# One embedding kernel, one core: the expert stage's down weights are fetched from ScalarE's queue when the router's stage opens

## The chip, the core and the metric

The kernel runs on 1 core of one Trainium2 chip. What is measured is device time in microseconds (us) of one execution. Before the change the median of 3 runs is 677.76 us (677.23 to 678.54).

The core has five engines with instruction streams of their own: TensorE (PE; its weight loads are shown as PEld), VectorE (DVE), ScalarE (ACT), GpSimd (POOL) and SyncE (SP). They wait for each other through semaphores. SyncE, ScalarE and GpSimd can issue DMAs, each on a queue of its own (q1, q10 and q0 in the profile), and 16 DMA engines move the data of all queues.

## The reference

16 images and 16 texts go through five steps:

```python
img = tokens_of_patches(x)            # 16 x 49 x 192: layer norm and projection
txt = associative_memory(x_txt)       # 16 x 128 x 192: gather, norm, update of traces
h   = concat(img, txt)                # 16 x 177 tokens of 192
h   = h + ttt_attention(h)            # test-time-training layer, 12 heads
xn  = layernorm(h)
h   = h + xn_normed + top2_moe(xn)    # router: 192 -> 8 experts, the best 2 of them;
                                      # expert: silu(x @ w1[e]) @ w2[e], 192 -> 768 -> 192
```

The last line is only a sketch: what matters here is that a router chooses two of eight experts for each token, and that the second matrix of the experts, `w2` (8 x 768 x 192 in float32, 4608 KB), is needed only when the first expert's hidden layer is done.

## The kernel before

The kernel is written engine by engine, in blocks. A block is one stage; at its end all engines meet, and then begin the next one. The stages are the front (patches and texts), the attention, the router (`route_stage`) and the experts (`expert_stage`).

The tokens lie in `h` as 8 pairs of images (`PAIRS`), 3 tiles of 128 rows to a pair. **The router's stage** has two halves.

The first half is a loop over the 8 pairs. ScalarE takes two square roots for the norms of all tiles (L1276, L1278), waits for VectorE (`ln_ready`) and for the three loads of the stage (`w_in` at 48, which is 16 for each load), and then normalises pair after pair into `xu` (`normalise`, L1286), two pairs ahead. VectorE scales the result into `xs` and adds it to `h` (`second_norm`, L1348 to L1351). TensorE turns `xs` (L1495, L1496), ScalarE takes the turned tile through `fgb` (`take_x`, L1295, L1296), and TensorE makes the logits. `xs` and `xu` have two buffers each. The buffer `xs[:, u]` is stored in DRAM in `table`, from where the experts will gather rows, so VectorE may write pair t there only when the store of pair t - 2 has landed (`tabled`).

The second half works on all tokens at once: VectorE finds the two best experts, TensorE ranks the tokens, VectorE gives each token a place in 52 slots of 128 rows, and TensorE places the row numbers with matmuls on one-hot matrices (`fill`, L1534). Then come the experts, 52 slots one after the other: rows are gathered from `table`, multiplied by the first weights, taken through silu, multiplied by `down_w` (L1737) and added to the output.

**SyncE's queue in the router's stage** has this order: three small loads (the router's weights `rt_hi`, `rt_lo`, and `fgb`, scale and shift of the norm; L1218 to L1220); for each pair one store of `xs` to the table (L1224) and four of `h` to the output (L1229, L1230), each behind the semaphore of the engine that makes the data; then the one load of `down_w` (L1231), which nothing on SyncE holds but the order of the queue; then the waits for the stores.

```python
                sp.dma_start(rt_hi[:], router[0:P]).then_inc(w_in, 16)
                sp.dma_start(rt_lo[0:LO], router[P:DM]).then_inc(w_in, 16)
                sp.dma_start(fgb[:].rearrange("p a b -> p (a b)"), ffn_gb).then_inc(w_in, 16)
```

`down_w` has 128 partitions with 36 KB each. It lies in memory that the attention has left free by then. TensorE waits for it (`experts_in` at 16) at the opening of the expert stage, behind five matmuls that only keep it busy (L1694).

Of the kernel before, what the change touches and what calls it, by code (L numbers as in the profile page):

```python
# [28 lines left out]
EXP, FF = 8, 768  # L29
FC = FF // P  # L30
# [11 lines left out]
def early_fusion(nc: bass.Bass, win, w5, gb5, tok_b, ids, ids_next, link, wte, txt_gb, wprojT, wvalT, woutT,  # L42
# [24 lines left out]
    def late(t, k):  # L67

        return not isinstance(t, int) or t >= k

    whole = ExitStack()
    with whole:
# [1088 lines left out]
        def route_stage(ctx):  # L1161
# [40 lines left out]
            def schedule(eng, before, step):  # L1202

                before()
                step(0, 0)
                step(1, 1)
                with eng.Fori(1, PAIRS // 2 - 1) as i:
                    step(i * 2, 0)
                    step(i * 2 + 1, 1)
                step(PAIRS - 2, 0)  # L1210
                step(PAIRS - 1, 1)

            def more(t, k):
                return not isinstance(t, int) or t + k < PAIRS

            @block.sync
            def _(sp):
# [3 lines that stand above are left out]
                for t in range(PAIRS):  # L1221
                    sp.wait_ge(xs_ready, t + 1)

                    sp.dma_start(table[3 * t * P:3 * t * P + N3].rearrange("(k p) d -> p k d", p=P), xs[:, t % 2]).then_inc(tabled[t % 2], 16)  # L1224

                    sp.wait_ge(res_ready, t + 1)
                    for j in range(2):
                        r = (2 * t + j) * TOKENS
                        sp.dma_start(acc[r:r + PATCHES], h[64 * j:64 * j + PATCHES, 3 * t]).then_inc(summed, 16)  # L1229
                        sp.dma_start(acc[r + PATCHES:r + TOKENS], h[:, 3 * t + 1 + j]).then_inc(summed, 16)  # L1230
                sp.dma_start(down_w[:], fw2.rearrange("p (e c d) -> p e c d", e=EXP, c=FC)).then_inc(experts_in, 16)  # L1231
                sp.wait_ge(tabled[0], 8 * PAIRS)
                sp.wait_ge(tabled[1], 8 * PAIRS)
                sp.wait_ge(summed, 16 * 4 * PAIRS)
# [38 lines left out]

            @block.scalar
            def _(act):
                nc.scalar.activation(r1[:], h_mv[:, :, 1], ACT.Sqrt, bias=eps5[:]).then_inc(std1, 1)  # L1276
                act.wait_ge(v2_ready, 1)
                nc.scalar.activation(r2[:], r2[:], ACT.Sqrt, bias=eps5[:]).then_inc(std2, 1)  # L1278
                act.wait_ge(ln_ready, 1)
                act.wait_ge(w_in, 48)  # L1280

                def normalise(t, u):
                    if late(t, 2):
                        act.wait_ge(res_ready, t - 1)
                    for k in range(3):
                        last = nc.scalar.activation(xu[:, u, k], h[:, ds(t * 3 + k, 1)].rearrange("p a d -> p (a d)"), ACT.Identity,  # L1286
                                                    bias=shift[:, ds(t * 3 + k, 1)], scale=r1[:, ds(t * 3 + k, 1)])
                    last.then_inc(xu_ready, 1)

                def take_x(t, u):  # L1290
                    act.wait_ge(xT_ps, t + 1)
                    if late(t, 2):
                        act.wait_ge(logit_ps, t - 1)
                    c = 1024 * u
                    nc.scalar.activation(ft_hi[:, u], psb[:, c:c + N3], ACT.Identity, bias=fgb[:, 1, 0:1], scale=fgb[:, 0, 0:1])  # L1295
                    nc.scalar.activation(ft_lo[0:LO, u], psb[0:LO, c + 512:c + 512 + N3], ACT.Identity, bias=fgb[0:LO, 1, 1:2],  # L1296
                                         scale=fgb[0:LO, 0, 1:2]).then_inc(xT_ready, 1)

                def before():
                    normalise(0, 0)  # L1300
                    normalise(1, 1)

                def step(t, u):
                    take_x(t, u)
                    if more(t, 2):
                        normalise(t + 2, u)
                schedule(act, before, step)
                act.wait_ge(gap_ready, 1)
                nc.scalar.activation(gap[:], gap[:], ACT.Exp).then_inc(exp_ready, 1)

                def gates_of(t, u):

                    act.wait_ge(one_hot, t + 1)

                    if late(t, BUF):
                        act.wait_ge(placed, t + 1 - BUF)
                    for n in range(3):
                        last = nc.scalar.activation(of_slot[:, u, 0, n, 1], in_slot[:, u, 0, n], ACT.Identity, bias=zeros[:, 0:1],
                                                    scale=gate[:, 0, ds(t * 3 + n, 1)])
                    last.then_inc(gate_ready, 1)  # L1320
                for t in range(PAIRS):
                    gates_of(t, t % BUF)
# [445 lines left out]
        experts_in = sem("experts_in")  # L1768
# [31 lines left out]
        down_w = whole.enter_context(nc.sbuf_tensor("down_w", [P, EXP, FC, DM], f32))  # L1800
# [103 lines left out]
```

## Time and profile before

| what | us |
|---|---|
| median of 3 runs (lowest, highest) | 677.76 (677.23, 678.54) |
| the profiled execution | 675.91 |
| its span in the trace | 674.1 |
| TensorE busy in the span | 610.9 (91%) |
| VectorE busy | 407.1 (60%) |
| ScalarE busy | 226.2 (34%) |
| GpSimd busy | 251.7 (37%) |
| router's stage, first DMA issue to the next stage's first matmul | 327.65 to 392.70 |
| expert stage, to the end | 392.70 to 674.1 |

The profile is one execution, and its times count from the start of the span. Its mean granted TensorE clock is 0.972 of full speed (2.4 GHz). Busy shares are means over stages that have different limits, so a change in one stage is read from that stage's own rows: a group of rows has one view each, and a row of the timeline gives the start, the duration, the engine, the line of the kernel and the instruction, and in brackets the idle time before it with what ended that. A DMA's row on an engine's queue (SPq, ACTq) is the issue alone; the time to landing stands apart.

### The profile page before, as it was taken

What the parts mean: (1) busy time and instruction counts of PE and PEld (TensorE: products, weight loads), DVE (VectorE), ACT (ScalarE), POOL (GpSimd) and SP (SyncE); (2) the same over time, 40 slices, a digit from 0 to 9 for tenths busy, and PEclk for the clock granted to TensorE, in tenths of its full rate; (3) what the DMA queues carried; (4) which work ended last, traced back from release to release, by engine and by line L of the source; (5) the groups of instructions that cost most, each with busy time, mean ns of one, the idle gap of its engine ahead of it and who ended that gap; (6) DMA issues with size and microseconds to landing.
All of it is one profiled execution on the core that took longest, in us unless ns stands there. A gap on an engine that the chain in (4) does not pass through costs nothing. (4 is left out here: it accounts for less than half of the span.)

```text
span 674.1 us, 12274 instructions
## 1 busy us (share of the span) xinstructions
PE 610.9 (91%) x3368; PEld 496.3 (74%) x3369; DVE 407.1 (60%) x1126; ACT 226.2 (34%) x496; POOL 251.7 (37%) x261
## 2 busy tenths in 40 slices
PE   6799899999899999998797679999999999999993
PEld 2355577976687887865484559988889989989883
DVE  3486768570879888885567924554554554554551
ACT  1224332033545454540381523223323322323320
POOL 6511342016777300000100723545545545545542
PEclk9999999998999999999896889999999999999998
DMA  6996000003222000000167001222222222222210
GB/s 152 220 234 175 24 1 1 1 21 104 77 88 71 23 1 0 0 1 0 49 218 286 1 24 22 37 41 35 41 41 35 35 39 35 41 41 35 40 23 0
DMA packets 28650, 39.00 MB, mean 58 GB/s; under 512 B 6443, under 2 KB 24703, under 8 KB 28495
## 3 DMA queue, kind: packets, MB, share of 16 engines
q1 hardware_dynamic: 17310, 26.04, 13.6%
q0 software_dynamic: 10752, 11.08, 10.2%
q10 hardware_dynamic: 560, 1.55, 0.9%
q8 instruction: 14, 0.23, 0.2%
q14 instruction: 14, 0.11, 0.1%
HBM read 28.07 MB, written 9.76 MB: 56 GB/s over the span
## 5 line engine op out<-in xcount | busy, mean ns | idle before, releaser
L1592 POOL DMA_INDIRECT out_h<-exp_ys,exp_into x52 | 82.8, 1592 | 119.5 <-DVE exp_ys L1673 115.0
L1737 PE MATMUL ps<-down_w,exp_hT 128*128 x624 | 113.3, 331 | 1.6 <-DVE exp_hT L1662 1.1
L1737 PEld LDWEIGHTS ps<-down_w,exp_hT 128*128 128x128 f32 x624 | 100.0, 190 | 6.5 <-issue 4.0
L1626 ACT ACTIVATE exp_hs<-ps 128x768 f32<-128x768 f32 x52 | 42.2, 811 | 181.6 <-PE ps L1718 181.6
L1649 DVE COPY exp_meta<-exp_xs 128x1 f32<-128x1 f32 x52 | 8.0, 154 | 122.7 <-ACT exp_xg L1619 122.7
L1718 PE MATMUL ps<-all_room,exp_xA_hi 128*128 x208 | 58.5, 362 | 7.2 <-DVE exp_xB L1656 5.1
L1583 POOL DMA_INDIRECT exp_xs<-table,exp_row x52 | 51.5, 990 | 25.0 <-issue 15.4
L1718 PE MATMUL ps<-all_room,exp_xB 128*128 x208 | 53.3, 337 | 0.0
L1662 DVE COPY exp_hT<-ps 128x768 f32<-128x768 f32 x52 | 49.3, 949 | 2.9 <-PE ps L1728 2.8
L1718 PEld LDWEIGHTS ps<-all_room,exp_xA_hi 128*128 128x128 f32 x208 | 35.0, 187 | 18.9 <-issue 18.6
L1728 PE MATMUL ps<-all_ident,exp_hs 128*128 128x128 f32 x312 | 42.6, 273 | 0.9 <-ACT exp_hs L1626 0.9
L1728 PEld LDWEIGHTS ps<-all_ident,exp_hs 128*128 128x128 f32 x312 | 37.3, 141 | 2.3 <-ACT exp_hs L1626 1.2
L1718 PEld LDWEIGHTS ps<-all_room,exp_xB 128*128 128x128 f32 x208 | 37.6, 188 | 0.0
L1238 POOL MEMSET route_rt_lo<- 64x8 f32 x1 | 0.1, 99 | 100.2 <-POOLq L1798 100.2
L1048 PE MATMUL ps<-att_wall_hi,ttt_xt_hi 128*128 128x192 f32 (+1 forms) x144 | 35.9, 330 | 0.7 <-ACT ttt_xt_lo L774 0.7
L1049 PE MATMUL ps<-att_wall_lo,ttt_xt_lo 65*128 65x192 f32 (+1 forms) x144 | 35.6, 328 | 0.0
L1718 PE MATMUL ps<-all_room,exp_xA_lo 128*128 x104 | 35.0, 336 | 0.0
L1618 ACT ACTIVATE exp_xg<-ps,all_fgb 128x128 f32<-128x128 f32 x52 | 23.5, 453 | 12.7 <-PE ps L1706 12.7
L1048 PEld LDWEIGHTS ps<-att_wall_hi,ttt_xt_hi 128*128 128x128 f32 x144 | 24.8, 189 | 2.1 <-ACT ttt_xt_lo L774 1.5
L211 POOL TENSOR_TENSOR front_xm<-front_xb,early_mask 128x193 f32<-128x193 f32 x16 | 9.2, 574 | 45.5 <-PE ps L578 39.0
L1673 DVE TENSOR_SCALAR exp_ys<-ps,all_slot_gate 128x192 f32<-128x192 f32 x52 | 21.7, 418 | 7.0 <-PE ps L1737 5.4
L1049 PEld LDWEIGHTS ps<-att_wall_lo,ttt_xt_lo 65*128 65x128 f32 x144 | 25.6, 189 | 0.0
(372 smaller groups left out, 1340.4 us busy)
## 6 DMA issues: line engine op xcount, KB each, us to landing
down_w<-in_fw SPq DMA_DIRECT2D x1, 4608.0 KB, 14.8
all_room<-in_win SPq DMA_DIRECT2D x8, 480.0 KB, 31.8
all_room<-in_w SPq DMA_DIRECT2D x5, 720.0 KB, 15.9
ttt_up<-in_fw SPq DMA_DIRECT2D x16, 192.0 KB, 2.4
ttt_up<-in_fw SPq DMA_DIRECT2D x32, 96.0 KB, 2.6
table<-route_xs SPq DMA_DIRECT2D x8, 289.5 KB, 3.1
out_h<-all_h SPq DMA_DIRECT2D x16, 96.0 KB
front_later<-early_tok ACTq DMA_DIRECT2D x4, 378.0 KB
```

The source lines that it names most:

```text
L211: nc.gpsimd.tensor_tensor(xm[:, u], xb[:, u], mask[:, b:b + 1].to_broadcast([P, DM + 1]), MUL).then_inc(masked_out, 1)
L1048: nc.tensor.matmul(ps[:, slot, 0:n], xt_hi[:, u, tile_cols(k)], wall_hi[:, c], start=True, stop=False)
L1049: return nc.tensor.matmul(ps[:, slot, 0:n], xt_lo[:, u, tile_cols(k)], wall_lo[:, c], start=False, stop=True)
L1583: pool.indirect_dma_start(out=xs[:, u], out_offset=None, in_=table, in_offset=bass.IndirectOffsetOnAxis(ap=row[:, u:u + 1], axis=0)).then_ ...
L1592: pool.indirect_dma_start(out=acc, out_offset=bass.IndirectOffsetOnAxis(ap=into[:, u:u + 1], axis=0), in_=ys[:, u], in_offset=None, comput ...
L1618: nc.scalar.activation(xg[:, u, 0], psb[:, XC:XC + P], ACT.Identity, bias=fgb[:, 1, 0:1], scale=fgb[:, 0, 0:1])
L1626: nc.scalar.activation(hs[:, u].rearrange("p (b f) -> p b f", b=2), psb[:, 1024 * u:1024 * u + 1024].rearrange("p (b f) -> p b f", b=2)[:, ...
L1662: nc.vector.tensor_copy(hT[:, u].rearrange("p (b c) n -> p b (c n)", b=2), psb[:, HTC:HTC + 1024].rearrange("p (b f) -> p b f", b=2)[:, :, ...
L1673: nc.vector.tensor_scalar(ys[:, u], psb[:, YC:YC + DM], slot_gate[:, ds(s, 1)], None, MUL).then_inc(y_ready, 1)
L1718: last = nc.tensor.matmul(psb[:, o:o + HALF], x, w[:, ds(e * FF + HALF * b, HALF)], start=(n == 0), stop=(n == len(parts) - 1))
L1728: last = nc.tensor.transpose(psb[:, o:o + P], hs[:, u, P * c:P * c + P], ident[:])
L1737: last = nc.tensor.matmul(psb[:, YC:YC + DM], hT[:, u, c], down_w[:, ds(e, 1), c].rearrange("p a d -> p (a d)"), start=(c == 0), stop=(c = ...
```

## The change

The load of `down_w` leaves SyncE's queue, where it stood behind the 40 stores, and becomes the first instruction of ScalarE in the router's stage. Source, destination, shape and semaphore stay.

```diff
             @block.sync
...
                         sp.dma_start(acc[r + PATCHES:r + TOKENS], h[:, 3 * t + 1 + j]).then_inc(summed, 16)
-                sp.dma_start(down_w[:], fw2.rearrange("p (e c d) -> p e c d", e=EXP, c=FC)).then_inc(experts_in, 16)
                 sp.wait_ge(tabled[0], 8 * PAIRS)
...
             @block.scalar
             def _(act):
+                act.dma_start(down_w[:], fw2.rearrange("p (e c d) -> p e c d", e=EXP, c=FC)).then_inc(experts_in, 16)
                 nc.scalar.activation(r1[:], h_mv[:, :, 1], ACT.Sqrt, bias=eps5[:]).then_inc(std1, 1)
                 act.wait_ge(v2_ready, 1)
```

On ScalarE, around the end of the attention (L818 is its last activation, the branches lead from one stage to the next, `in_fw` is the tensor of the weights in DRAM), the order differs as follows:

```order
 L818 ACTIVATE ttt_stdo<-ttt_varo,all_eps 128x36
 L1798 UNCONDITIONAL_BRANCH
-L1274 UNCONDITIONAL_BRANCH
+L1273 UNCONDITIONAL_BRANCH
+L1275 DMA down_w<-in_fw 128x9216
 L1276 ACTIVATE route_r<-all_h_mv,all_eps 128x24
 L1278 ACTIVATE route_r<-route_r,all_eps 128x24
```

The DMA is now ahead of the first square root; the rest of ScalarE's instructions stand as before.

On SyncE, at the end of the router's stage, the last stores of `h` to the output and the branch to the expert stage:

```order
## SP: 109 rows in the other, 108 in this; 5 lines of difference
@@ -106,4 +106,3 @@
 L1229 DMA out_h<-all_h 49x192
 L1230 DMA out_h<-all_h 128x192
-L1231 DMA down_w<-in_fw 128x9216
 L1801 UNCONDITIONAL_BRANCH
```

The load is gone from there, and the three small loads and all stores keep their places. Lines of the kernel from L1231 to L1275 stand one lower after the change.

## Rows read from the trace of the kernel before

**Rows 1.** SyncE's own waits: line, for whom; us in total, times, longest.

```profile
SPq L1801 <- PEq L1801: 37.6, 1, 37.6
```

**Rows 2.** View of the tensor down_w: duration ns min/median/max, first and last start.

```profile
L1737 PE MATMUL ps<-down_w,exp_hT x624: 326/326/425, 405.3 to 663.9; 128*128 x156
L1231 SPq DMA_DIRECT2D down_w<-in_fw x1: 432/432/432, 353.3 to 353.3; - x1
...
DMA to landing us min/median/max: 14.8/14.8/14.8
```

**Rows 3.** Timeline of SyncE's queue as the router's stage opens.

```profile
328.59 0.58 SPq L1220 DMA_DIRECT2D all_fgb<-in_ffn_gb  x1
332.79 0.40 SPq L1224 DMA_DIRECT2D table<-route_xs  x1
```

**Rows 4.** Timeline of ScalarE, the same stretch.

```profile
327.68 0.32 ACT L1276 ACTIVATE route_r<-all_h_mv,all_eps 128x24 f32<-128x24 f32 x1 [8.06 <-PEq L1798]
...
330.48 2.74 ACT L1286 ACTIVATE route_xu<-all_h,route_shift,route_r 128x192 f32<-128x192 f32 x6 [1.17 <-DMA all_fgb<-in_ffn_gb]
```

**Rows 5.** Timeline of VectorE, the same stretch.

```profile
329.34 0.30 DVE L1336 RECIPROCAL route_r<-route_r 128x24 f32<-128x24 f32 x1 [0.38 <-ACT route_r L1278]
331.93 0.17 DVE L1348 COPY route_xs<-all_con 128x3 f32<-128x3 f32 x1 [2.29 <-ACT route_xu L1286]
...
336.95 0.17 DVE L1348 COPY route_xs<-all_con 128x3 f32<-128x3 f32 x1 [2.11 <-ACT route_xu L1286]
```

**Rows 6.** View of the tensor front_later: ScalarE's own DMA issues, ns min/median/max.

```profile
L256 ACTq DMA_DIRECT2D front_later<-early_tok x4: 772/796/1386, 10.1 to 71.1; - x4
```

**Rows 7.** DMA view, 328 to 331: packets in all; an issue, KB, us to landing.

```profile
DMA packets 368, 0.01 MB, mean 3 GB/s; under 512 B 368, under 2 KB 368, under 8 KB 368
...
all_fgb<-in_ffn_gb SPq DMA_DIRECT2D x1, 2.0 KB, 1.8
```

**Rows 8.** DMA view, 356 to 358, in the middle of the down_w transfer.

```profile
DMA packets 25, 0.92 MB, mean 461 GB/s; under 512 B 0, under 2 KB 0, under 8 KB 0
```

**Rows 9.** DMA view, 20 to 22: packets, MB and share of each queue.

```profile
q1 hardware_dynamic: 41, 0.24, 50.8%
q10 hardware_dynamic: 39, 0.12, 27.9%
q0 software_dynamic: 48, 0.11, 22.2%
```

**Rows 10.** DMA view, 26 to 28.

```profile
q1 hardware_dynamic: 54, 0.33, 69.8%
q0 software_dynamic: 55, 0.10, 25.4%
```

**Rows 11.** View of the tensor early_tok, 8.5 to 9.5 and 10 to 11.

```profile
L194 POOL DMA_INDIRECT early_tok<-in_wte,early_ids_s x1: 951/951/951, 9.0 to 9.0; - x1
DMA to landing us min/median/max: 2.6/2.6/2.6
...
L194 POOL DMA_INDIRECT early_tok<-in_wte,early_ids_s x1: 1203/1203/1203, 10.2 to 10.2; - x1
DMA to landing us min/median/max: 10.4/10.4/10.4
```

**Rows 12.** Stretches of 2 us: engines' busy us, TensorE's granted clock, DMA share, GB/s.

```profile
334.00:336.00 2.00, 2.00 (x9) 1.57 (x8) 0.83 (x2) 1.63 (x4) 0.00 (x0) 0.50 0.70 220
386.00:388.00 2.00, 2.00 (x11) 2.00 (x11) 1.63 (x3) 0.00 (x0) 1.38 (x3) 0.50 0.00 0
```

**Rows 13.** Timeline of TensorE, the router's first transpose and the placing.

```profile
332.91 0.36 PE L1495 MATMUL ps<-all_ident,route_xs 128*128 128x128 f32 x1 [2.39 <-DVE route_xs L1349]
375.24 1.56 PE L1534 MATMUL ps<-route_of_slot,route_of_row 128*128 128x104 f32 x12 [0.48 <-issue]
384.73 7.24 PE L1534 MATMUL ps<-route_of_slot,route_of_row 128*128 128x104 f32 x36 [0.98 <-issue]
```

**Rows 14.** View of the tensor table, 332 to 333: the first table store.

```profile
DMA to landing us min/median/max: 3.9/3.9/3.9
```

## The prediction

> **What bounds the kernel now.** I read the page first, then the views of the one tensor that moves, then the queues around it. The span is one long chain through five stages, and the router's stage ends when TensorE has placed the last pair: SyncE stands 37.6 us at the end of that stage with nothing to do [rows 1]. So SyncE's last transfer is not what ends the stage. The view of `down_w` says the same from the other side: it is issued at 353.3, has landed 14.8 us later, at 368.1, and its first reader is a matmul at 405.3 [rows 2]. There are 37 us of slack on that landing. **No wait for `down_w` exists that the change could remove, so its gain on the path is 0.** The question is what the transfer meets in its new place.
>
> What is tight there: SyncE issues three small loads as the stage opens, the last at 328.59 [rows 3], and ScalarE may not start to normalise before all three are in (`w_in` 48). It starts at 330.48, and the 1.17 us of idle time before it end with the landing of `fgb` [rows 4]. VectorE's first product, TensorE's transposes, the stores and every later step follow from that activation; VectorE is idle 2.29 us for it [rows 5]. The landing of these tiny loads is therefore on the path of the whole kernel, and from now on it shares the DMA engines with 4608 KB.
>
> **The change, part by part.**
>
> *SyncE loses one issue* of 0.432 us [rows 2], behind the last store. It waits there anyway [rows 1]: 0.
>
> *ScalarE gains one issue* ahead of its first activation at 327.68 [rows 4]. The same transfer cost SyncE 0.432; the other DMAs of ScalarE's queue took 0.77 to 1.39 [rows 6]. The two square roots and VectorE's chain behind them move back by that. VectorE's last link ends at 329.34 + 0.30 = 329.64 [rows 5], and ScalarE waits until 330.48, so 0.84 is free: 0 on the path, 0.55 at the worst. If the wait for `fgb` grows, it covers even that.
>
> *The stretch from 354 to 368 becomes empty* of traffic. Nothing in it waited for a DMA: 0.
>
> *The transfer stands beside the three loads.* This is the term that counts. The loads are 128, 64 and 128 rows, and the DMA view counts 368 packets for them, which is 320 rows and 16 closing writes each: one packet a row [rows 7]. So an engine (there are 16) has 9, 5 and 9 of them. `down_w` too is one packet a row, of 36 KB: 25 packets carried 0.92 MB [rows 8]. That is 8 on each engine. By the trace, 14.8 from issue to landing less the 1.8 of a tiny load [rows 2, 7] leaves 13.0 for 8, **1.6 us a packet**.
>
> How do two queues share an engine? The front stage shows it. With SyncE's queue, ScalarE's and GpSimd's all loaded, the packets moved in 2 us are 41, 39 and 48, though the bytes are 0.24, 0.12 and 0.11 MB [rows 9]; with two of them, 54 and 55, at 0.33 and 0.10 MB [rows 10]. Turns are equal in packets, not in bytes. A gather of 128 rows issued at 9.0, just ahead of that traffic, landed in 2.6; the next, at 10.2, took 10.4 [rows 11]: 7.8 more, beside packets of only 6 KB (0.24 MB in 41).
>
> So beside packets of 36 KB the second and third load (5 + 9 packets an engine, more than `down_w`'s 8) give way to every packet of `down_w` once, and are through when `down_w` is through. `down_w` is issued at about 327.7, as early as ScalarE's first activation, and lands 14.8 later: 342.5. `fgb` lands with it, since what is left of it then is a few rows of 16 bytes. ScalarE then starts 342.5 - 330.48 = 12.0 later. Lower end: on most engines the last packet is through one packet (1.6) sooner, +10.4. Upper end: ScalarE's issue takes 1.39, not 0.43, +13.0. I take **+11.8 us**, near the full landing, because the slowest of the 16 engines decides for both, and a little under it, because `fgb` need not wait for `down_w`'s closing writes: a start at 342.3.
>
> *The stores.* They start 2.3 us after normalising does, at about 344.6, when `down_w` is in: no contention, 0.
>
> *TensorE's clock.* It was 1.2 GHz (0.50) in 334 to 336 already [rows 12], after TensorE had been idle for 2.39 us [rows 13]; now it idles some 14 us, and begins as slowly: about 0. Later in the stage it falls again, and the stretch 386 to 388 runs at 0.50 [rows 12]. Where such a stretch falls may change with the shift. The last 36 placing matmuls took 7.24 us there, where 12 took 1.56 before [rows 13], so 7.24 - 4.68 = 2.6 could come back; another such stretch might cost as much, but five of the six batches wait for other engines anyway. I take 0, and keep 2.6 less and 2 more for the range.
>
> **Sum:** 0 + 0 + 0 + 11.8 + 0 + 0 = +11.8 against the profiled execution: 675.9 (span 674.1 and 1.8 around it) gives 687.7. That execution lies 1.85 under the median of the three runs, 677.76; on the median, 677.8 + 11.8 = 689.6. I forecast **689.5**. The mechanism's own range, with 2.6 less and 2 more upon the ends, is +7.8 to +15.0, 685.6 to 692.8.
>
> **The rivals.**
>
> *Several rows in one turn.* If an engine took a bunch of small rows each time that it leaves the 36 KB queue, `rt_lo` and `fgb` would need two turns, 3.2 us, and normalising would start at 333.7. But then `down_w` is still moving when the stores begin. The first table store has 24 rows an engine, two turns more, 3.2; it lands 3.9 after its issue at 332.79 [rows 3, 14], at 336.7, and VectorE may overwrite the buffer at 336.95 [rows 5], so 0.25 of it is free. Total 3.2 + 2.95 = +6.2, **684.0**. For it: GpSimd's queue q0 did put several of its rows of 768 bytes in one packet, 0.11 MB in 48 being 2.3 KB each [rows 9]. Against it: the loads of SyncE's queue count one packet a row [rows 7]. The Trainium skill ("DMA: Bandwidth & Descriptors", Queues, rings and completion order) says that an engine empties a whole packet, typically some 9 to 17 descriptors, before it goes to the next queue; by that rule this rival is the forecast, the trace agrees for q0 and not for the three loads.
>
> *Not slower: the small rows pass beside the large ones.* If the rows of two queues move on an engine at once, or the three loads are on their way before `down_w`'s first packet, nobody waits. It decides at `fgb`'s landing: at 330.4 or before, and with the table store in 4.2 us after its issue, the change costs 0 and the time is **677.8**, give or take a clock stretch. For it: the loads and the transfer are issued within a microsecond. Against it: `fgb` is issued 0.9 after `down_w`, and even if all three escape, the stores meet the transfer; and the gather above lost 7.8. The Trainium skill (the same page, Rules for kernel authors) advises to issue a DMA early and wait on it late so that its cost overlaps with work; by that rule the time stays, and the landing of `down_w` would bear it out, but not the loads beside it.
>
> *The change does nothing at all* can't be: the built program has the DMA ahead of ScalarE's first activation of the stage.
>
> **How the numbers follow.** Wait of `fgb` to the end of `down_w`: 0.78. Bunches: 0.11. Passing beside: 0.07. Something beyond 693 (a code load behind 36 KB packets that holds an engine, a queue that commits further ahead): 0.04. The range reaches down to 683 to take in the bunches and up to 693: about 0.85 inside. About 0.2% (1.4 us) is what a measurement of this kernel can tell from no change. Slower: 0.78 + 0.11 + 0.04 = 0.93; of the 0.07, 0.05 within and 0.02 faster by a clock stretch.
>
> **What would show it.** In the changed profile: `down_w` issued at about 327.7 and landed by some 342.5; the idle time before ScalarE's first `route_xu` some 12 to 13 us, ended by `all_fgb` or a `route_rt` load; `fgb`'s landing 13 us after its issue, not 1.8; stores, placing and experts as before but 11 to 12 us later; no traffic where it stood before. Wrong, if that idle time is under 3 us; the step on turns is wrong if it is 4 to 7 and the table store lands late. Wrong on the other side, if the expert loop or the placing, not the opening, holds the difference.

## The result, and the profile after

| | before | after |
|---|---|---|
| median of 4 runs (lowest, highest), us | 677.98 (677.23, 678.54) | 688.76 (688.02, 690.82) |
| ratio after / before, 95% interval | | 1.0165 (1.014 to 1.0189) |
| the profiled execution, us | 675.91 | 688.86 |
| its span, us | 674.1 | 687.1 |

The change makes the kernel 10.8 us slower; 689.5 was forecast. The place is the opening of the router's stage. ScalarE's timeline there (start, us, operation, and in brackets the idle time before it with what ended it), to be read beside [rows 4]:

```profile
329.68 0.39 ACTq L1275 DMA_DIRECT2D down_w<-in_fw  x1
330.12 0.32 ACT L1276 ACTIVATE route_r<-all_h_mv,all_eps 128x24 f32<-128x24 f32 x1 [8.49 <-PEq L1798]
331.42 0.31 ACT L1278 ACTIVATE route_r<-route_r,all_eps 128x24 f32<-128x24 f32 x1 [0.99 <-DVE route_r L1334]
343.56 2.74 ACT L1286 ACTIVATE route_xu<-all_h,route_shift,route_r 128x192 f32<-128x192 f32 x6 [11.82 <-DMA all_fgb<-in_ffn_gb]
```

The three activations are the ones of before. The third waited 1.17 us for `fgb` then and waits 11.82 now. The DMA view of 327.5 to 345 says why (packets, MB and share of each queue; then the issues with KB and us from issue to landing):

```profile
q10 hardware_dynamic: 144, 4.72, 66.0%
q1 hardware_dynamic: 368, 0.01, 1.1%
...
down_w<-in_fw ACTq DMA_DIRECT2D x1, 4608.0 KB, 13.6
route_rt_hi<-in_router SPq DMA_DIRECT2D x1, 4.0 KB, 2.1
route_rt_lo<-in_router SPq DMA_DIRECT2D x1, 2.0 KB, 11.8
all_fgb<-in_ffn_gb SPq DMA_DIRECT2D x1, 2.0 KB, 12.9
```

The 368 packets of SyncE's queue (q1) are those of [rows 7], 0.01 MB, and now need 13 us beside the 144 of `down_w` (q10). `fgb` took 1.8 before. The same view in stretches of 2 us shows the turns: 332 to 334, 334 to 336, 336 to 338, 338 to 340, 340 to 342 and 342 to 344, one after the other.

```profile
q10 hardware_dynamic: 17, 0.63, 72.5%
...
q10 hardware_dynamic: 29, 1.07, 123.6%
q1 hardware_dynamic: 18, 0.00, 0.5%
...
q10 hardware_dynamic: 18, 0.66, 76.7%
q1 hardware_dynamic: 18, 0.00, 0.5%
...
q10 hardware_dynamic: 30, 1.11, 127.9%
q1 hardware_dynamic: 30, 0.00, 0.8%
...
q10 hardware_dynamic: 18, 0.66, 76.7%
q1 hardware_dynamic: 18, 0.00, 0.5%
...
q1 hardware_dynamic: 140, 0.00, 3.9%
q10 hardware_dynamic: 16, 0.00, 0.5%
```

In 332 to 334 no small row moves at all. From 336 to 342 each stretch has as many small rows as rows of 36 KB: 18 and 18, 30 and 30, 18 and 18. The 84 small ones from 334 to 342 are the 80 packets of `rt_lo`, which lands at 341.85, and the first 4 of `fgb`. Only when `down_w` is through, after 342, do the last 140 packets go, all of them `fgb`'s and all within one stretch.

What follows is late by the same amount and otherwise as it was. VectorE, then TensorE:

```profile
345.01 0.17 DVE L1348 COPY route_xs<-all_con 128x3 f32<-128x3 f32 x1 [12.94 <-ACT route_xu L1286]
...
350.11 0.17 DVE L1348 COPY route_xs<-all_con 128x3 f32<-128x3 f32 x1 [2.20 <-ACT route_xu L1286]
```

```profile
345.99 0.45 PE L1495 MATMUL ps<-all_ident,route_xs 128*128 128x128 f32 x1 [13.47 <-DVE route_xs L1349]
...
386.11 5.86 PE L1534 MATMUL ps<-route_of_slot,route_of_row 128*128 128x104 f32 x36 [1.92 <-POOLq L1269]
...
405.02 2.38 PE L1694 MATMUL ps<-all_con,all_ones 128*128 128x512 f32 x5 [0.73 <-PEq L1801]
```

Pair 2 is written at 350.11 after 2.20 us of waiting for ScalarE, as in [rows 5] (2.11): the table store does not hold it. TensorE is idle for 13.47 us, where it was 2.39 [rows 13].

Taken apart by those events, the difference of the two spans is:

| stretch | before | after | difference |
|---|---|---|---|
| start to the stage's first DMA issue | 327.65 | 329.65 | +2.00 |
| to the first `route_xu` on ScalarE | 2.83 | 13.91 | **+11.08** |
| to the expert stage's first matmul | 62.22 | 61.46 | -0.76 |
| to the end | 281.4 | 282.08 | +0.68 |
| span | 674.1 | 687.1 | +13.0 |

The first line lies ahead of everything that the change touches. The profiled execution of before is 2.07 under its median and that of after 0.10 over it, so 13.0 - 2.2 = 10.8 is what the medians differ by, and the 11.08 of the opening, with -0.08 of the two lines below it, makes 11.0: the opening is the whole of it, to within 0.2.

### The profile page after: what moved, and what is told of

Same layout as the page of the kernel before. It is cut to its first block and busy times, and to the rows that moved or that the text cites. A ratio compares the mean times of both kernels' runs of the same rounds, so it can differ in the third digit from the quotient of the medians.

```text
span 687.1 us, 12274 instructions
## 1 busy us (share of the span) xinstructions
PE 612.9 (89%) x3368; PEld 497.6 (72%) x3369; DVE 408.3 (59%) x1126; ACT 225.7 (33%) x496; POOL 251.7 (37%) x261
## 3 DMA queue, kind: packets, MB, share of 16 engines
q1 hardware_dynamic: 17166, 21.32, 11.5%
q0 software_dynamic: 10752, 11.08, 9.9%
## 5 line engine op out<-in xcount | busy, mean ns | idle before, releaser
L1261 POOL TENSOR_TENSOR route_of_slot<-route_in_slot,route_taken 128x312 f32<-128x312 f32 x8 | 8.9, 1115 | 53.6 <-DVE route_in_slot L1459 51.5
L350 DVE TENSOR_REDUCE front_ss<-front_sq 128x8 f32<-128x512 f32 x16 | 10.9, 684 | 25.5 <-ACT front_sq L279 25.4
## 6 DMA issues: line engine op xcount, KB each, us to landing
down_w<-in_fw ACTq DMA_DIRECT2D x1, 4608.0 KB, 13.6
```

Of the source, the lines that this page charges most:

```text
L350: nc.vector.reduce_sum(ss[:, u], sq[:, u].rearrange("p (h d) -> p h d", h=HM), axis=AX).then_inc(ss_ready, 1)
L1261: nc.gpsimd.tensor_tensor(of_slot[:, u, :, :, 0], in_slot[:, u], taken[:, :, ds(t * 3, 3)].unsqueeze(3).to_broadcast([P, 2, 3, SLOTS]), MU ...
```

## The experiments

**Theory:** a large transfer at the stage's opening takes turns, packet by packet, with SyncE's small rows; whoever waits for such rows waits for the transfer. **Rivals:** ScalarE's queue or its issue is what costs; or only the three loads are hurt, and the rest of the stage would bear the transfer. All runs are compared with the kernel before on the same chip. The ratios have 95% intervals; they are taken from all executions and need not be the quotient of the two medians. Differences in us are of medians.

| edit | median | before | ratio |
|---|---|---|---|
| 1. same queue, issued late | 678.21 | 678.23 | 0.9995 (0.9974 to 1.0016) |
| 2. ScalarE, behind the three loads | 690.57 | 678.23 | 1.019 (1.0165 to 1.0215) |
| 3. SyncE, behind the three loads | 692.32 | 678.23 | 1.0191 (1.0135 to 1.0247) |
| 4. half of it early | 683.9 | 678.23 | 1.0097 (1.0071 to 1.0122) |
| 5. early in eight pieces | 688.0 | 677.52 | 1.0153 (1.0113 to 1.0194) |
| 6. early, the three loads long before | 689.02 | 677.52 | 1.0169 (1.0128 to 1.0211) |
| 7. the three loads long before, alone | 676.79 | 677.52 | 0.999 (0.9965 to 1.0015) |
| 8. as 6, and no wait for table stores | 677.36 | 678.07 | 1.0006 (0.9978 to 1.0035) |
| 9. as 8, with `down_w` late | 677.28 | 678.07 | 1.0001 (0.9976 to 1.0025) |

**1. The queue alone.** The DMA stays on ScalarE's queue and moves from the stage's opening to the end of the loop over pairs.

```diff
             def _(act):
-                act.dma_start(down_w[:], ...).then_inc(experts_in, 16)
                 nc.scalar.activation(r1[:], h_mv[:, :, 1], ACT.Sqrt, bias=eps5[:]).then_inc(std1, 1)
...
                 schedule(act, before, step)
+                act.dma_start(down_w[:], ...).then_inc(experts_in, 16)
                 act.wait_ge(gap_ready, 1)
```

> The down weights' load stays on ScalarE's queue, but is issued behind ScalarE's last take_x, just ahead of the wait for gap_ready, some 27 us later. Theory (the loads wait because 36 KB packets stand between their rows): nothing small is in flight then, so the three loads land 1.8 us after their issue, ScalarE's first normalisation has about 1.2 us of idle time before it, and the kernel takes the time of before, 677 to 679.5 us. Rival (an issue on ScalarE, or its queue, is itself dear): 1 us or more above before, and more as the issue holds back what follows on ScalarE.

It runs like before, with 1.19 us of idle time for `fgb`. At this place ScalarE's queue costs nothing that can be measured; so it is the moment that costs.

**2. Behind the three loads.** ScalarE issues the transfer when its wait for the loads is over, so that they cannot meet.

```diff
             def _(act):
-                act.dma_start(down_w[:], ...).then_inc(experts_in, 16)
...
                 act.wait_ge(w_in, 48)
+                act.dma_start(down_w[:], ...).then_inc(experts_in, 16)
```

> ScalarE issues the load as soon as the three small loads are in, ahead of its first normalisation. Theory (turns go packet by packet between the queues): the loads land in 1.8 us, but the first table store has 25 packets on an engine against 8 of 36 KB, so it lands only when the down weights are in, some 13.6 us after their issue at 330.5; VectorE's write of pair 2 waits for it until about 344 instead of 337: 7 us above before (6 to 8.5), 685 us, and the idle time before that write is ended by the DMA of table. Rival (only tiny rows suffer, stores of 772-byte rows pass): 0 to 1 above before.

The loads are free (`fgb` lands in 1.8 again), and the kernel is slower still, by 12.3 us. The direction was expected, the size was not. VectorE's timeline, the view of the table's first two stores, and SyncE's timeline:

```profile
347.28 0.17 DVE L1348 COPY route_xs<-all_con 128x3 f32<-128x3 f32 x1 [12.82 <-DMA table<-route_xs]
```

```profile
DMA to landing us min/median/max: 13.5/14.1/14.7
```

```profile
335.12 5.91 SPq L1229 DMA_DIRECT2D out_h<-all_h  x1
```

Pair 2 waits 12.82 us for the first table store, which lands 14.7 after its issue where it took 3.9 [rows 14]; `down_w` itself took 16.3, where the expectation had 13.6. Behind it, SyncE stands 5.91 us in the issue of one store. From the stage's opening to the writing of pair 2 it is 347.28 - 326.84 = 20.44 us, against 9.30 before: +11.1. The rest comes after the wait. Stretches of 2 us (engines' busy time, TensorE's granted clock, DMA share, GB/s):

```profile
350.00:352.00 2.00, 2.00 (x7) 1.13 (x5) 0.27 (x1) 2.00 (x5) 0.00 (x0) 0.50 0.76 245
354.00:356.00 2.00, 2.00 (x8) 1.41 (x7) 1.27 (x3) 0.81 (x2) 0.00 (x0) 0.50 0.01 4
358.00:360.00 2.00, 2.00 (x11) 1.93 (x12) 0.41 (x3) 0.00 (x0) 0.00 (x0) 0.50 0.25 77
```

TensorE had idled 10.42 us until 348.17, and then works without a gap at 1.2 GHz (0.50) until the stretch 362 to 364 shows 0.73. From pair 2 to pair 7 VectorE needs 20.23 us, against 13.27 before: +7.0. With 1.9 us gained in the rest of the stage that makes the stage 81.25 us, 16.2 more than its 65.05. That is for the two profiled executions, which lie 1.3 over and 2.3 under their medians; the medians differ by 12.3.

**3. One queue.** The same place in time, but on SyncE's own queue, right behind the three loads.

```diff
                 sp.dma_start(fgb[:].rearrange("p a b -> p (a b)"), ffn_gb).then_inc(w_in, 16)
+                sp.dma_start(down_w[:], ...).then_inc(experts_in, 16)
                 for t in range(PAIRS):
...
-                act.dma_start(down_w[:], ...).then_inc(experts_in, 16)
```

> The load goes back to SyncE's queue, right behind the three small loads and ahead of the stores; no second queue is in use. Theory: rows of one queue go in order, so the three loads land in 1.8 to 2.2 us; the first table store stands behind all of the down weights and lands at about 344 to 345; VectorE's write of pair 2 waits for it: 7.5 us above before (6.5 to 9). Rival (what costs is that two queues are in use at once): the time of before, within 1 us.

The stores are hurt as much without a second queue: `fgb` lands in 1.8, the first two table stores in 13.9 and 12.9, and VectorE waits 11.98 us for the first of them. So this harm needs no second queue; here the stores stand behind the transfer in the order of one queue. The Trainium skill ("DMA: Bandwidth & Descriptors", Rules for kernel authors) says that transfers issued from different engines run on the same 16 DMA engines; the trace agrees, as the first store lands 14.7 after its issue with two queues and 13.9 with one. The size was again not expected: 6.5 to 9 us were, and the medians differ by 14.1. In the profiled execution pair 2 is written 9.9 us later than before, and TensorE's clock stays at 0.50 until 368, so that pair 2 to pair 7 takes 22.39 us, against 13.27.

**4. Half of it.** Experts 0 to 3 early (rows of 18 KB), the rest behind the stores; TensorE waits for both.

```diff
-                act.dma_start(down_w[:], ...).then_inc(experts_in, 16)
+                act.dma_start(down_w[:, 0:EXP // 2], ...[:, 0:EXP // 2]).then_inc(experts_in, 16)
...
+                sp.dma_start(down_w[:, EXP // 2:EXP], ...[:, EXP // 2:EXP]).then_inc(experts_in, 16)
...
-                pe.wait_ge(experts_in, 16)
+                pe.wait_ge(experts_in, 32)
```

> Half of the down weights (experts 0 to 3, rows of 18 KB, 8 packets on an engine) is issued where the change issues all of it, the other half where it stood before. Theory: the wait of fgb lasts as long as the early transfer, whose packets take half as long: the early half lands about 7.6 us after its issue and fgb with it, so ScalarE's idle time is about 6 us and the kernel is 5 us above before (4.4 to 6), 683 us. Rival (a fixed cost of a transfer on ScalarE's queue): 10 to 12 above before, as with the whole. Rival (several rows in one turn): at most 3.

As expected, +5.7 us. ScalarE's timeline:

```profile
337.60 2.74 ACT L1287 ACTIVATE route_xu<-all_h,route_shift,route_r 128x192 f32<-128x192 f32 x6 [6.45 <-DMA all_fgb<-in_ffn_gb]
```

The early half lands in 8.2, `fgb` in 7.5, the wait is 6.45 where it was 1.17: with half the bytes in as many rows, about half the cost. The turns are one to one here too: between 334 and 336 the small loads move 48 packets and `down_w` 48.

**5. The same bytes in smaller rows.** Eight DMAs, one per expert, 4.6 KB a row.

```diff
-                act.dma_start(down_w[:], ...).then_inc(experts_in, 16)
+                for e in range(EXP):
+                    act.dma_start(down_w[:, e], ...[:, e]).then_inc(experts_in, 16)
...
-                pe.wait_ge(experts_in, 16)
+                pe.wait_ge(experts_in, 16 * EXP)
```

> The whole of the down weights is issued by ScalarE at the stage's opening as in the change, but in 8 DMAs, one an expert: rows of 4.6 KB, 64 packets on an engine. Theory (turns packet by packet, so that the size of a packet sets the wait): the 14 packets of rt_lo and fgb on an engine wait some 0.2 us each and fgb lands 3 to 6 us after its issue, not 12.9. The 8 issues themselves hold ScalarE some 3 us before its first root, so normalising starts about 2.5 us later than before, and the first table store, 25 packets on an engine among those of 4.6 KB, lands some 2 to 3 us too late for pair 2: 5 us above before (3 to 7.5). Rival (a queue is served transfer by transfer, or bytes decide): fgb lands with the last of the down weights, 11 us or more above before.

The loads land early, as expected, but the time is 10.5 us above before and not 3 to 7.5. The DMA view of 326 to 336, and VectorE's timeline:

```profile
table<-route_xs SPq DMA_DIRECT2D x1, 289.5 KB, 8.6
...
route_rt_lo<-in_router SPq DMA_DIRECT2D x1, 2.0 KB, 3.6
all_fgb<-in_ffn_gb SPq DMA_DIRECT2D x1, 2.0 KB, 4.6
```

```profile
344.09 0.17 DVE L1349 COPY route_xs<-all_con 128x3 f32<-128x3 f32 x1 [6.72 <-DMA table<-route_xs]
```

With rows an eighth as long `fgb` lands in 4.6 instead of 12.9, long before the last of the bytes. But these are not turns of one row each. `rt_lo`'s 80 packets all go between 329.75 and 330.50 and `fgb`'s 144 between 331.25 and 332.25; in 331 to 332, 143 of `fgb`'s packets go beside 88 of `down_w`. Each of the eight DMAs has 144 packets, and by 330.00 and 331.50 there have gone 134 and 286: the loads pass as the first and the second of the eight come to their ends. The edit makes the rows shorter and the transfers too, and which of the two lets the loads pass is not shown.

ScalarE, held 4.09 us by the eight issues, no longer waits for `fgb`. But the transfer is still moving when the first table store starts, and that lands in 8.6. The cost has moved from one wait to the other: pair 2 is written 7.9 us later than before, counted from the opening, and with TensorE's clock at 0.50 until 352 the stretch from pair 2 to pair 7 takes 17.00 us, against 13.27.

**6. The loads out of the way.** The three small loads are issued some 100 us earlier, at the end of the attention's loads, into buffers of their own (a declaration ahead of the stages), and `down_w` stays where the change put it.

```diff
                 pairwise(sp, EXP * FF // PART, load_up)
+                sp.dma_start(rw_hi[:], router[0:P]).then_inc(w_in, 16)
+                sp.dma_start(rw_lo[0:LO], router[P:DM]).then_inc(w_in, 16)
+                sp.dma_start(fgb[:].rearrange("p a b -> p (a b)"), ffn_gb).then_inc(w_in, 16)
...
-                sp.dma_start(rt_hi[:], router[0:P]).then_inc(w_in, 16)
-                sp.dma_start(rt_lo[0:LO], router[P:DM]).then_inc(w_in, 16)
-                sp.dma_start(fgb[:].rearrange("p a b -> p (a b)"), ffn_gb).then_inc(w_in, 16)
```

> The three small loads are issued 100 us earlier, by SyncE at the end of the attention's loads; the down weights are issued as in the change. Theory: no wait for a load is left, normalising starts about 0.4 us earlier than before, and the victim is now the first table store, which lands with the down weights some 13.6 us after the opening; VectorE's write of pair 2 waits for it: 4.6 us above before (3.5 to 6). Rival (the loads were the only victim): 0.4 below before.

+11.5 us, as bad as the change itself, without any wait for `fgb`: ScalarE normalises 0.37 us after VectorE's last link. VectorE's timeline:

```profile
344.15 0.17 DVE L1348 COPY route_xs<-all_con 128x3 f32<-128x3 f32 x1 [10.30 <-DMA table<-route_xs]
```

The rival that only the three loads are hurt falls here. The expectation of +4.6 had the store land with `down_w`, 13.6 after the opening. `down_w` took 15.8, and the store, 12.2 after its own issue, came in 1.1 behind it, so pair 2 is 7.8 us later than before; and TensorE's clock was again at 0.50 in the loop that followed, with 20.12 us from pair 2 to pair 7.

**7. The loads alone.** Experiment 6 with `down_w` where it was before.

> The kernel before with the three small loads issued 100 us earlier, by SyncE at the end of the attention's loads, and the down weights where they stood. Theory: ScalarE's 1.17 us of idle time before its first normalisation falls to the 0.3 us that VectorE's last reciprocal leaves, so 0.8 us are saved (0.3 to 1.2 below before), about what can't be told from no change. Rival (other waits take its place): 0.

The idle time before normalising is 0.37, so 0.8 us is gone from ScalarE's timeline, but in the times no difference can be told.

**8 and 9. Both waits away.** To 6 is added that `xs` gets eight buffers, one for each pair, in memory shared with the placing's one-hot matrices. VectorE then waits for the table stores once, ahead of the placing (TensorE's loop is written out for this). 9 is the same kernel with `down_w` behind the stores on SyncE's queue.

```diff
-            xu, xs = sb("xu", [P, 2, 3, DM]), sb("xs", [P, 2, 3, ROW])
+            xu = sb("xu", [P, 2, 3, DM])
+            share = sb("share", [P, BUF * 6 * (P + 3 * SLOTS)])
+            xs = share[:, 0:TILES * ROW].rearrange("p (a b) -> p a b", a=TILES)
...
                         dve.wait_ge(xT_ps, t - 1)
-                        dve.wait_ge(tabled[u], (t // 2) * 16 if isinstance(t, int) else t * 8 - 8 * u)
...
+                dve.wait_ge(tabled[0], 8 * PAIRS)
+                dve.wait_ge(tabled[1], 8 * PAIRS)
                 for t in range(PAIRS):
                     rows_of(t, t % BUF)
```

> The down weights are issued where the change issues them, the three small loads 100 us earlier, and xs has a buffer for each of the 8 pairs (in the memory of of_row, of_slot and in_slot, which are written later), so that no step waits for a table store before the placing; TensorE's loop over the pairs is written out for that. Theory (the early transfer costs only through two waits, w_in and tabled): with both gone it costs nothing; within 1.5 us of its control, the same kernel with the late issue, and 677 to 679 us. The table stores still land late, the down weights some 16 us after their issue. Rival (the early transfer also slows code loads, stores at the stage's end or TensorE's clock by itself): 3 us or more above the control.

> The control of the run before: early small loads, 8 buffers of xs, TensorE's loop written out, and the down weights behind the stores on SyncE's queue as before. Theory: nothing waited for stores or loads but 0.8 to 1.2 us at the opening, so 0.8 us below before, give or take 1; 676 to 679 us.

With the early transfer 677.36, without it 677.28, before 678.07: no difference. In 8 the transfer runs at the stage's opening (`down_w` 15.8) and the table store is as late as ever; the view of the table's store issued there, and VectorE at pair 2:

```profile
DMA to landing us min/median/max: 11.8/11.8/11.8
```

```profile
337.60 0.17 DVE L1351 COPY route_share<-all_con 128x3 f32<-128x3 f32 x1 [1.53 <-ACT route_xu L1290]
```

Nobody waits for that store, and TensorE's clock stays at 1.00 from 336 to 346. The two waits, for the small loads and for the table store's buffer, with what the idle time does to TensorE's clock behind them, are thus the whole path by which the early transfer costs time, as far as the intervals of some 2 us can tell. No version is faster than before by more than can be measured.

## Why the prediction held, and where it was off

By its own steps:

- **No wait for `down_w` to gain.** It lands 13.6 after its issue at 329.68, and its first reader starts at 417.7. Shown again by 9 against 8.
- **SyncE's issue and the emptied stretch: 0.** From normalising to the experts the stage took 61.46, against 62.22.
- **ScalarE's issue: 0.** It took 0.39; VectorE's chain then ended at 332.07, and ScalarE went on waiting until 343.56. Experiment 1 bears out that the queue is harmless.
- **Turns equal in packets; `fgb` lands with `down_w`.** Borne out for rows of 36 and 18 KB by the counts (18 and 18, 30 and 30; 48 and 48 in experiment 4) and by `fgb`'s landing, 7.5 with half the transfer. Not for the rows of 4.6 KB in experiment 5, where more small rows than large ones went in a stretch. Nor were the turns equal from the start: 33 rows of `down_w` had gone by 334, ahead of the first of `rt_lo`. The Trainium skill ("DMA: Bandwidth & Descriptors", Queues, rings and completion order) says that an engine drains a packet of typically 9 to 17 descriptors before it turns to another queue; here, from 336 to 342, a turn was one row on either queue.
- **Its size: forecast +11.8, measured +11.08.** This is the mis-sized term, and two errors in it partly cancel. It was built on the 14.8 us of [rows 2], and in the new place the transfer took 13.6, which is 1.2 less. And it let ScalarE start 0.2 ahead of `down_w`'s landing, since only a few small rows would be left by then; with no turns at the start 140 of `fgb`'s 144 packets were left, and ScalarE started 0.28 behind that landing (343.56 against 329.68 + 13.6).
- **Stores: 0.** The first table store landed in 4.0 us. This holds only because normalising had waited: in 2, 3, 5 and 6, where it had not, the stores were what VectorE waited for.
- **TensorE's clock: about 0.** It restarted at 0.50 after 13.47 us of idleness and was back before 350 (below); the whole stretch from normalising on, the placing included, differs by -0.76, within the 2.6 less and 2 more. That the zero held is luck: no row told that the clock would return at once. After idle times of 10.42, 9.29 and 7.57 us in experiments 2, 3 and 6 it did not, and pair 2 to pair 7 took some 7 to 9 us longer than before. As much here, even less the 1.9 that experiment 2 gained in the rest of the stage, would have put the time at some 694 to 696, above the range (an estimate from these numbers).

The rival of several rows in one turn falls with the counts beside rows of 36 KB. Its remark that the stores come next was sound, its price of 2.95 us for them was not: in experiment 6, the nearest case, where no load is waited for, pair 2 is written 344.15 - 327.07 = 17.08 us after the opening, 7.8 later than before (9.30), and the clock adds to that. Of the rival that the rows pass side by side one part happened: `rt_hi`, issued 0.03 us before `down_w`, landed in 2.1. The two issued after did not.

## What to carry to other kernels

Before a large transfer is moved to an earlier place, look at what small transfers with a waiting engine behind them are in flight there: loads that open a stage, stores whose buffer is awaited. Beside rows of 36 KB a few KB took 13 us and a store of 290 KB 14.7, and for the store it made no difference which queue the transfer was on. Moving the transfer past one such wait is not enough when the next one lies within its duration; the end of the stores, where before had it, is a place where nobody waits. With both waits taken away, in experiment 8, the early place cost nothing that could be measured, and gained nothing either.

## What the hardware showed

**The first rows went alone.** `rt_lo` was issued at 330.05 and had no packet in 332 to 334, while `down_w` moved 17; the strict turns came only after. The same is seen where the transfer and the rows beside it are others. In experiment 4 `rt_lo`, issued at 329.47, has no packet from 331.5 to 333.5, while 45 rows of 18 KB move; in 2 and 6 the first table stores, issued at 332.41 and 331.81, have none before 336 and 335. From issue to first packet it is some 3 to 5 us each time, where a load alone had landed after 1.8. What makes that delay was not tried.

**The clock after a stop.** After 13.47 us of idleness TensorE in the changed kernel was back at full clock in under 5 us:

```profile
346.00:348.00 2.00, 2.00 (x10) 1.60 (x11) 1.91 (x4) 0.76 (x2) 0.00 (x0) 0.50 0.58 180
348.00:350.00 2.00, 2.00 (x11) 1.49 (x9) 0.00 (x0) 2.00 (x6) 0.00 (x0) 0.81 0.38 116
350.00:352.00 2.00, 1.97 (x16) 1.78 (x16) 1.59 (x4) 2.00 (x6) 0.00 (x0) 1.00 0.84 272
```

After 10.42 us in experiment 2 it stayed at 0.50 for some 14 us, busy all the while. Such a stretch needs no early transfer: experiment 9, whose profiled execution took 683.09, had one after an idle time of only 1.59 us. Three of its twelve executions took over 682, at a mean clock of 0.962 to 0.964; the other nine took 675.66 to 678.26, at 0.967 to 0.974. Two of the profiled one's stretches:

```profile
336.00:338.00 2.00, 2.00 (x6) 0.96 (x4) 0.67 (x2) 2.00 (x5) 0.00 (x0) 0.50 0.69 222
...
346.00:348.00 2.00, 2.00 (x8) 1.41 (x7) 1.26 (x4) 0.71 (x2) 0.00 (x0) 0.50 0.01 4
```

There pair 2 to pair 7 took 356.76 - 337.33 = 19.43 us, against 13.27 before. So the 7 us that experiments 2 and 6 cost in this loop, beyond the store's wait, come with the clock; why it returns at once in one case and late in another stays open.
